# A graph layer on one core: unused slots with other table rows, one mixing step written out, and the accumulator cleared by another engine

## What was changed

Every slot that holds no edge gets a column of its own, made from an index pattern `p * 32 + j`, in place of `PADCOL`; the pattern is written into `keys` by GpSimd, and two operations of VectorE make the keys of it (a third is added where the blocks' own slots are made). `block_row` moves to another part of the scratch space. The last mixing step is a Python loop that issues the scaling of the next tile ahead of the add of this one and waits only for this one's scaling. The clearing of `acc` moves from GpSimd, in the block that unpacks the keys, to VectorE, behind the row masks of the first turn.

```diff
-    LARGEST = 131071.9921875 - (8191 - PADCOL) * 2.0 ** -7
+    IDLE = 0x47FFE000
...
+        pad_cols = carve(LW, I32)
...
-        block_row, changes = carve(NG), giota
+        block_row, changes = partner.rearrange("p u c -> p (u c)")[:, 0:NG], giota
...
-                pool.memset(keys_b, LARGEST).then_inc(constants_made, 1)
+                pool.iota(keys[:].bitcast(I32), pattern=[[1, SW]], base=0, channel_multiplier=32).then_inc(constants_made, 1)
...
+                c.tick(dve.tensor_single_scalar(pad_cols, keys[:, 0:LW].bitcast(I32), (1 << COLBITS) - 1, ALU.bitwise_and))
+                c.link(dve.tensor_single_scalar(keys_b.bitcast(I32), keys[:].bitcast(I32), IDLE, ALU.bitwise_or))
...
-                c.tick(dve.tensor_single_scalar(base_i, base_i, (P << COLBITS) + PADCOL, ALU.bitwise_or))
+                c.tick(dve.tensor_single_scalar(base_i, base_i, P << COLBITS, ALU.bitwise_or))
...
-                c.link(dve.tensor_tensor(keys_b[:, EC:EC + LW].bitcast(I32), idle_i, base_i.to_broadcast([P, LW]), ALU.bitwise_or))
+                c.link(dve.tensor_tensor(idle_i, idle_i, base_i.to_broadcast([P, LW]), ALU.bitwise_or))
+                c.link(dve.tensor_tensor(keys_b[:, EC:EC + LW].bitcast(I32), idle_i, pad_cols, ALU.bitwise_or))
...
-            with dve.Fori(0, NT) as t:
-                c.turn(t, 2)
-                y = qkv[:, bass.ds(t, 1), HID:HID + D].rearrange("p a c -> p (a c)")
-                xt = X[:, bass.ds(t, 1), :].rearrange("p a c -> p (a c)")
-                c.link(dve.scalar_tensor_tensor(y, y, n2[:, bass.ds(t, 1)], gout, ALU.mult, ALU.mult))
-                c.link(dve.tensor_tensor(xt, xt, y, ALU.add))
-            c.done(NT)
+            c.straight()
+
+            def scaled(t):
+                y = qkv[:, t, HID:HID + D]
+                return c.tick(dve.scalar_tensor_tensor(y, y, n2[:, t:t + 1], gout, ALU.mult, ALU.mult))
+
+            made = scaled(0)
+            for t in range(NT):
+                before, made = made, scaled(t + 1) if t + 1 < NT else None
+                c.need(before)
+                dve.tensor_tensor(X[:, t, :], X[:, t, :], qkv[:, t, HID:HID + D], ALU.add)
+            c.done(1)
...
-            @block.gpsimd
-            def _(pool):
-                pool.memset(acc[:], 0.0).then_inc(cleared, 1)
...
+                    if not isinstance(m, int) or m == 0:
+                        wait(dve, "acc_cleared", 1)
...
                 row_masks(0)
+                dve.memset(acc[:], 0.0).then_inc(S["acc_cleared"], 1)
                 turns(dve, step)
```

More of the change, by code:

```diff
@@ L911, in attention @@
             ps_last = [pb(s2, f"ps_last{i}", [P, 512]) for i in range(GP)]
-            turned, last_turned, chain, cleared, ranks_made, breaks_made, kept = (sem(n) for n in (
-                "keys_turned", "last_turned", "slot_chain", "acc_cleared", "ranks_made", "breaks_made", "ranks_stored"))
+            turned, last_turned, chain, ranks_made, breaks_made, kept = (sem(n) for n in (
+                "keys_turned", "last_turned", "slot_chain", "ranks_made", "breaks_made", "ranks_stored"))
             block = s2.enter_context(nc.Block())
-            @block.gpsimd
-            def _(pool):
-                pool.memset(acc[:], 0.0).then_inc(cleared, 1)
             @block.sync
@@ L1001, in attention @@
                      ["ranks_in", "in_row_t_made", "left_copied", "hr_copied", "hr_turned", "so_far_made", "in_group_made", "left_spread", "top_turned", "slot_chain2",
-                      "below_made", "extras_made", "exp_made", "in_row_turned", "in_row_kept", "messages_made", "last_messages_made", "summed", "row_chain", "delta_made",
+                      "below_made", "extras_made", "exp_made", "acc_cleared", "in_row_turned", "in_row_kept", "messages_made", "last_messages_made", "summed", "row_chain", "delta_made",
                       "scale_made", "carried", "part_made", "acc_added", "ready", "finish_chain"])
```

## What the kernel has to compute

```python
xn = _layernorm(x)
h = (xn @ W).reshape(n, 4, 64)
e = leaky_relu((a_l * h).sum(-1)[row] + (a_r * h).sum(-1)[col])   # per edge and head
ex = exp(e - segment_max(e, row)[row])
gnn = segment_sum(ex / segment_sum(ex, row)[row] * h[col], row)   # graph attention
q, k, v = split(rmsnorm(xn, g_pre) @ w_qkv)                       # linear attention ("mix")
out = einsum(context(k, v, mem_kv), softmax(q)) @ w_out + b_out
mix = out / max(norm(out), 1e-12) * g_out * sqrt(256) + xn
x = x + gnn + mix
x = x + top2_of_8_experts(_layernorm(x))
```

## The kernel as it stood

| What | Value |
|---|---|
| median of 3 runs | 4517.96 us |
| profiled execution, and its span | 4519.01 us, 4517.1 us |
| busy: TensorE, VectorE, ScalarE, GpSimd | 57%, 69%, 43%, 46% |
| gathers (L1050): 1,808 from 1072.5 to 3425.0 | busy 1801.1, mean 0.996 us; idle before them 576.5, of it 546.4 issue |
| ScalarE waiting for gathered rows (L1065) | 253.1 us in 52 of 113 turns, 145.61 of it before the first turn |
| row masks of the first turn (L1101) | 1074.63, 0.78 us long |

### One profiled run, no edit

How to read it: one execution, slowest core, us unless ns; L and a number is a source line. 1 busy time by engine, 2 the same in 40 slices (tenths; PEclk the granted TensorE clock), 3 DMA queues, 4 the chain that set the end, 5 groups by cost and what they waited for, 6 DMA issues and landing times. The chain is left out here.

```text
span 4517.1 us, 69549 instructions
## 1 busy us (share of the span) xinstructions
PE 2557.7 (57%) x15043; PEld 2018.8 (45%) x15043; DVE 3139.2 (69%) x8102; ACT 1939.8 (43%) x5940; POOL 2094.9 (46%) x2038
## 2 busy tenths in 40 slices
PE   0011166522666666666666666666663505999996
PEld 0011133311444444444444444444442504999996
DVE  7999977545666666666666666666665745888885
ACT  3000022231545455554545555455552114777774
POOL 0000000004777777777777777777772062222221
PEclk9965578565777877777777777777776557999998
DMA  2000000003454454444444444444455525777775
GB/s 71 0 0 0 12 24 28 6 0 108 131 129 129 133 129 133 128 130 131 127 133 128 132 129 128 134 128 132 127 123 52 200 88 163 212 212 214 210 209 166
DMA packets 257578, 516.07 MB, mean 114 GB/s; under 512 B 57276, under 2 KB 163590, under 8 KB 255568
## 3 DMA queue, kind: packets, MB, share of 16 engines
q0 software_dynamic: 107616, 268.44, 25.0%
q1 hardware_dynamic: 140784, 234.70, 16.1%
q10 hardware_dynamic: 8960, 11.04, 0.7%
HBM read 452.74 MB, written 66.75 MB: 115 GB/s over the span
## 5 line engine op out<-in xcount | busy, mean ns | idle before, releaser
L1050 POOL DMA_INDIRECT rows<-table,indices x1808 | 1801.1, 996 | 576.5 <-issue 546.4
L1251 PE MATMUL ps_sum<-rows,keys 128*128 128x265 f32 x3616 | 1118.6, 461 | 249.4 <-ACT rows L1078 243.8
L1251 PEld LDWEIGHTS ps_sum<-rows,keys 128*128 128x128 f32 x3616 | 779.6, 227 | 487.8 <-ACT rows L1078 212.8
L1078 ACT ACTIVATE rows<-rows 128x64 f32<-128x64 f32 x3616 | 908.2, 338 | 0.0
L918 POOL MEMSET acc<- 128x12740 f32 x1 | 10.7, 10715 | 1033.3 <-POOLq L477 1033.3
L1113 DVE TENSOR_TENSOR_SCAN ps_hr<-lane_breaks,ps_hr 16x512 f32<-16x512 f32 x113 | 137.5, 1217 | 503.0 <-PE ps_hr L1227 503.0
L1172 DVE SCALAR_TENSOR_TENSOR acc<-acc,scale,part 128x65 f32 x1808 | 400.9, 282 | 73.9 <-DVE part L1165 23.1
L1661 POOL DMA_INDIRECT sums<-acc,token_i x112 | 179.4, 1602 | 551.6 <-DVE acc L1736 524.9
L1239 PE MATMUL ps_turned<-identb,in_row_t 128*128 128x128 bf16 x1808 | 230.6, 268 | 286.3 <-DVE rows L1136 205.3
L1074 ACT ACTIVATE keys<-ps_turned 128x512 f32<-128x512 bf16 x452 | 265.7, 588 | 259.6 <-PE ps_turned L1239 259.4
L1165 DVE TENSOR_TENSOR part<-ps_sum,scale 128x260 f32<-128x260 f32 x452 | 193.7, 429 | 231.4 <-issue 229.8
(11 more groups left out here) (331 smaller groups left out, 4070.4 us busy)
## 6 DMA issues: line engine op xcount, KB each, us to landing
acc<-in_L_ffn_W_dram SPq DMA_DIRECT2D x112, 1024.0 KB, 5.6
ranks<-ranks_kept SPq DMA_DIRECT2D x113, 512.0 KB
rows<-table,indices POOLq DMA_INDIRECT x1808
in_slots<-zero SPq DMA_DIRECT2D x8, 1806.0 KB, 21.6
acc<-in_slots SPq DMA_DIRECT2D x56, 258.0 KB
table<-acc ACTq DMA_DIRECT2D x49, 130.0 KB, 1.9
sums<-X SPq DMA_DIRECT2D x7, 896.0 KB, 9.9
X<-in_x_dram SPq DMA_DIRECT2D x6, 1024.0 KB
```

What stands on the lines that cost most here:

```text
L1050: pool.indirect_dma_start(rows[:, u, t, 0:TW], None, table, bass.IndirectOffsetOnAxis(indices[:, u, t:t + 1], 0)).then_inc(S[f"gathered{u} ...
L1078: act.activation(heads[:, t, h, 0:HD], heads[:, t, h, 0:HD], ACT.Copy, scale=heads[:, t, h, HD:HP]).then_inc(S["last_messages_made"], 1)
L1251: ins = pe.matmul(ps_sum[:, g, 0:TW + HEADS + 1], in_row[:, g * GT + k, :], rows[:, u, g * GT + k, 0:TW + HEADS + 1], start=(k == 0), stop ...
```

## A guess before measuring

Three places were taken to each set the end, as stages follow one another, with GpSimd's gather issue pacing the loop: 4518 - 47 - 10.5 - 21 + 2 = 4441 us, range 4420 to 4460.

## Timing with the edit

The edit saved 1.8% of the run time.

The changed kernel takes 4439.24 us (median of 4 runs, 4436.94 to 4441.66) against 4519.65 us of the kernel before beside it: a ratio of 0.9821, 95% interval 0.9804 to 0.9838. The profiled executions have spans of 4435.1 us and 4517.1 us, 82.0 us apart.

What follows compares the result with a forecast made beforehand.

Steps and rivals of the forecast that it cites:

- the mixing step: Last mixing step, VectorE alone: 87.4 us for 49 tiles falls to 40 us at about 0.82 us a tile; 47 saved.
- the 60 ns: Mixing step written out: some 60 ns of each operation overlap, as in the kernel's other runs of independent operations.
- The reason given: Mixing step: each of two operations waits for the one before, 35.5 + 7.3 us idle; written out, no wait is exposed.
- The unpacking: Start of the attention: without GpSimd's clearing beside the 11.74 us rank extraction, VectorE starts the gathers about 10.5 us earlier.
- The clearing moved to VectorE: VectorE's own clearing, 10 to 13 us, falls into its idle time between the row masks and the first gathered rows.
- The gather loop: GpSimd's gathers without a pause, 1.302 us each, 20.8 us a turn, set the pace; spread rows give back about 21.
- The slow end: Last turns' unused groups read one table row, so last rows are used 24 us after the last issue; spreading saves about 21.
- Other addresses don't change the pace: Gather loop: pace stays 20.8 us a turn; unused slots in the middle cause only waits caught up again, counted as nothing.
- The start: Added integer pass over the keys, a masking pass and one more operation at the start cost about 2 us.

## Review

### Why the prediction was right in its time, and which steps were wrong

Forecast were 4441 us, from 47 us saved in the mixing step, 10.5 us in the unpacking, 21 us at the end of the gather loop and 2 us lost at the start. Measured were 4439.24 us.

- The main cause, the mixing step: its stretch fell from 87.8 to 36.3 us, 51.5 us of the 82.0 us between the two traces. The forecast size was 47 us, because a tile was put at 0.82 us and takes 0.73. Two overlaps of the 60 ns that the prediction took would have made it 0.79; in the trace some 80 ns of each operation overlap. The reason given, that each operation waits for the one before, was half of it. Written out with all waits kept, the step took 48.6 us; as a loop with the next tile's scaling issued ahead and no wait for the operation just issued, 51.7 us. Either change alone removes 36 to 39 us, so it is the wait and the loop together that cost. VectorE stood still for 0.73 us ahead of each scaling in the loop with its waits, 0.20 us in the loop without them, and 0.04 us with the waits and no loop. In the code the wait for the add stands at the end of the turn; that the loop's own work starts only behind it is how these three numbers are read here, as the profile doesn't show that work.
- The unpacking: right. GpSimd's clearing held VectorE's first operation for 10.5 us; with the clearing put back on GpSimd that operation took 11.75 us again in place of 1.23. Of the 10.5 us, 9.8 reached the gathers. The Trainium skill, page "SBUF — State Buffer", section "Who interferes with whom", says that VectorE's two-port modes, which `tensor_scalar` can enter, and GpSimd block each other fully, and that the one that issues first keeps the ports that they share. The trace agrees: GpSimd started 0.05 us earlier and ended at 1048.33 us, VectorE at 1049.41.
- The clearing moved to VectorE: it was forecast to fall into idle time, and its 10.68 us do, with the gathers beside it at 0.95 us each. What was missed stands in the diff: the wait for it is issued not only ahead of the first of the 452 sums but ahead of all 432 in the hardware loop. Issued once, the kernel took 4413.42 us (4401.36 to 4423.39), so the repeated wait costs 26 us by medians, and the change as it stands gives away a quarter of what it could have saved. The traces put this down to gathers held up by VectorE, in two executions that lie further apart than the medians: GpSimd was busy with the gathers for 1803.3 and 1765.5 us, 37.8 us apart, the loops are 37.3 us apart, and GpSimd stood still between the gathers for the same 550.7 us. Multiplications of VectorE that ran as a gather began held 306 of the 1,808 gathers with the repeated wait and 124 with the wait issued once. VectorE's longer gaps, 15 us over all sums, and TensorE's granted clock, 0.78 in the loop with the waits and 0.80 without, add nothing of their own to that. That the longer gaps are what moved VectorE's operations against the gathers is argued, not shown.
- The gather loop: 21 us were forecast, all from the slow end, and 21.6 us measured between the first and last rows used. The slow end is as forecast: the last rows are used 2.8 us after the last issue, in place of 24.4. In the kernel with the wait issued once, left-over groups put back on one row brought turns of 26 to 28 us back, the last rows were used 25.0 us after the last issue in place of 2.7, and the kernel took 32 us more, of which 22 us are this end. That nothing else moved the loop is luck. GpSimd was busy with the gathers for 1801.1 us in the kernel before, 1803.3 us in the changed one and 1765.5 us with the wait issued once: the rest of the change had shortened them by 36 us, and the repeated waits took it back, neither of which was forecast.
- "Other addresses don't change the pace" was right for what it was meant for: with the wait issued once and the unused slots inside the blocks on one row again the kernel took 4414.65 us, 1 us more. But the pace is not fixed at 1.302 us a gather, as was taken. GpSimd issues without a pause in all kernels, yet a gather takes 976 to 1005 ns on average, by how VectorE's operations fall on it.
- The start: 2 us forecast, 0.9 us measured at the first scaling.

One thing stays open: why the gathers are held up less than in the kernel before, once the repeated wait is gone. From the kernel before to the one with the left-over groups on one row and a single wait there are 4524.12 - 4445.25 = 79 us, of which the mixing step, the unpacking and the start explain 60. The other 18 us lie in the gathers, busy for 1801.1 us in the one trace and 1782.9 us in the other. Which part of the change moved VectorE's operations to better moments is not shown: the blocks' unused slots would be one candidate, but put back alone they cost 1 us by medians.

### What to carry to other kernels

In a hardware loop, issue the next turn's independent operation ahead and leave the last operation of the turn unwaited: that gave 36 of the 51 us here without writing the loop out, and the idle time ahead of a turn's first operation fell from 0.73 to 0.20 us. A wait that is always satisfied is not free in a loop: here, ahead of 432 sums, it cost 26 us, in gathers of GpSimd that VectorE's operations held up more often. Before adding one that only the first turn needs, check that it is issued in the first turn only. Slots that carry no data should not all point to one address where many of them follow each other at the end of a stream that nothing comes after: here that cost 22 us, while the ones spread through the stream cost 1 us by medians.

### What the runs showed of the hardware

- A gather issued by GpSimd is held up by a VectorE multiplication of two operands in SBUF if that runs at a moment early in the gather, and not if it starts later. In the changed kernel's trace 20 multiplications of 0.69 us start in the first 0.14 us of a gather, and 19 of these gathers take 1.54 to 1.67 us in place of 0.95; 11 start 0.18 to 0.30 us after one, and none of these takes more than 0.97 us. Such a gather ends some 0.84 us after the multiplication. A multiplication that began before the gather and still runs 0.09 us into it holds it too, for what is left of it: 286 gathers of that trace. The same section of the Trainium skill's page "SBUF — State Buffer" says that an instruction with two SBUF inputs contends with GpSimd instructions that read SBUF, and infers that `tensor_tensor` leaves descriptor generation alone. The trace agrees with the first, as these gathers' indices lie in SBUF and they were held up; whether the sensitive moment is the reading of the indices, no run here shows.
- Where the 16 gathers of a turn all read one table row, the rows come 26 to 28 us after those of the turn before, against 20.5 us with spread rows, while GpSimd goes on issuing: its last gather starts 25.0 us before the last rows are used. The loss shows only in the wait of the engine that uses the rows.
- The same gather loop took 2333.3 us after the mixing step as it stands, and 2348.0 us after the one kept as a loop without waits, in a kernel whose four runs lie 1.6 us apart; 14.3 of the 14.7 us are gathers held up, busy for 1803.3 and 1817.6 us. Where two engines go round at nearly the same pace, a change ahead of the loop can move it by more than the term under study.
